# A first weight pass that serves two blocks of a selective-scan layer at once

## The edit

Blocks 0 and 1 become one phase: each of the 80 weight tiles is loaded once, used for both blocks, and stored as bf16. The tails of blocks 0 and 1 both run beside block 2. Block 1's activations take over the buffers of the output-projection and expert weights for that phase, so those are loaded at its end and after it. The first x tile is requested ahead of everything, weight casts are requested one by one behind the norms, and the choice of the expert moves behind the u stage.

```diff
+NPH = NIT - 1
+def blocks(ph):
+    return (0, 1) if ph == 0 else (ph + 1,)
+def unit(it, m):
+    return 2 * m + it if it < 2 else 16 * it + m
 def kind(n):
-    it, i = divmod(n, NT)
-    if it == 0:
+    ph, i = divmod(n, NT)
+    if ph == 0:
         return "stage" if is_a(i) else "cast"
-    if it == 1:
-        return "mem" if is_a(i) else "cast"
-    if it == 2 and 8 <= i < 24 and i % 2 == 1:
-        return "cast"
     return "mem"
 def is_stored(n):
-    it, i = divmod(n, NT)
-    if it == 0:
-        return is_a(i)
-    if it == 1:
-        return i < 24 and not (i >= 8 and i % 2 == 1) or 24 <= i < 56 and i % 2 == 1
-    return it == 2 and 8 <= i < 24 and i % 2 == 1
+    return n < NT
...
-        ud = sb("ud", [128, 16 * NW], BF16)
-        dy = sb("dy", [128, 16 * NW], BF16)
-        xh = sb("xh", [128, 16 * NW], BF16)
+        act = [sb("act%d" % i, [128, 16 * NW], BF16) for i in range(3)]
...
+        wo_lo, wo_hi = wo_sb[:, 0:16 * NW], wo_sb[:, 16 * NW:32 * NW]
+        ud = [act[0], act[1]] + [act[2]] * (NIT - 2)
+        dl = [wo_lo, wo_hi] + [act[0]] * (NIT - 2)
+        xh = [act[2], wf_sb] + [act[1]] * (NIT - 2)
+        yy = [act[0], act[1]] + [act[0]] * (NIT - 2)
+        x0 = [act[2].bitcast(F32), wf_sb.bitcast(F32)]
...
+            for ph in range(NPH):
+                its = blocks(ph)
...
+                if ph == 0:
+                    for m in range(16):
+                        if m in (6, 8, 10, 12):
+                            x_tile(1, (m - 6) // 2)
+                        u_unit(0, m)
+                    for m in range(16):
+                        u_unit(1, m)
+                elif ph == 1:
+                    wo_tile(0, 0)
+                    x_tile(2, 2)
+                    wo_tile(0, 1)
+                    x_tile(2, 3)
+                    wo_tile(0, 2)
+                    wo_tile(0, 3)
+                    for m in range(16):
+                        if m in (3, 8, 13):
+                            h_tile(0, m // 5)
+                        if m in (5, 10, 15):
+                            ff_tile(0, m // 5 - 1)
+                        u_unit(2, m)
...
+                    for b in its:
+                        dt_unit(b, m, n0 + 8 + m)
...
+                    for b in its:
+                        wait_weights(e, n)
+                        a_unit(b, m, n)
+                        wait_weights(e, n + 1)
+                        b_unit(b, m, n + 1)
...
-            for n in range(5):
-                load_cast(n)
-            e.wait_ge(v_c, 1)
+            load_cast(0)
+            e.wait_ge(v_c, 2)
             for t in range(-1, 4):
                 norm(1, x_ord(0, t))
...
+                load_cast(t + 2)
...
+            for i in range(8, NT):
+                load_cast(i)
...
+                if i == 64:
+                    e.wait_ge(pe_b, unit(1, 15) + 1)
+                if i >= 64:
+                    load_wo(i - 64)
...
+            e.wait_ge(pe_c, unit(1, 15) + 1)
+            for k in range(4):
+                load_wf(k)
+            for g in range(4):
+                norm(2, g)
+                norm(3, g)
+                load_wf(4 + g)
...
+            for n in range(NT):
+                i = (n - 18) // 2
+                if n % 2 == 0 and 0 <= i < 16:
+                    if i >= NS:
+                        e.wait_ge(a_wx, i - NS + 1)
+                    e.dma_start(stg[i % NS], wst[24 + 2 * i]).then_inc(ws_in[i % NS], 16)
...
+                store_w(n)
```

More of the change, by code:

```diff
@@ L29, with base, local, units @@
 NS = 3
+NPH = NIT - 1
 XPAIR = [1, 3, 5, 6]
+def blocks(ph):
+    return (0, 1) if ph == 0 else (ph + 1,)
+def base(ph):
+    return 0 if ph == 0 else 16 * (ph + 1)
+def local(it, m):
+    return 2 * m + it if it < 2 else m
+def unit(it, m):
+    return 2 * m + it if it < 2 else 16 * it + m
+def units(ph):
+    return [(m, it) for m in range(16) for it in blocks(ph)]
 def is_a(i):
@@ L63 @@
 OUT_COUNT = []
-for _n in range(NIT * NT):
+for _n in range(NPH * NT):
     CAST_COUNT.append((CAST_COUNT[_n - NR] if _n >= NR else 0) + int(kind(_n) == "cast"))
@@ L83, in wo_bank, with h_bank, ff_bank, u_ring @@
 def wo_bank(it, g):
+    if it == 0:
+        return (2, 4, 6, 0)[g]
+    if it == 1:
+        return 6 * (g % 2)
     return 2 if it == NIT - 1 and g % 2 == 1 else 0
-def ff_bank(it):
+def h_bank(it, g):
+    if it == 0:
+        return 6 if g == 3 else 0
+    if it == 1:
+        return 0
+    return 6 + g % 2
+def ff_bank(it, g):
+    if it == 1 and g == 0:
+        return 6
     return 4 if it == NIT - 1 else 0
 U_BANK = [2, 4, 6]
-DT_BANK = [4, 5, 2, 3]
 A_BANK = [4, 2, 3]
 B_BANK = [6, 7, 5]
-C_BANK = [2, 3, 4]
-Z_BANK = [7, 5, 6]
+def u_ring(it, m):
+    return (16 + m if it == 1 else m) % 3
+def u_bank(it, m):
+    return U_BANK[u_ring(it, m)]
+def dt_bank(it, m):
+    return ([2, 3, 4, 5] if it < 2 else [4, 5, 2, 3])[local(it, m) % 4]
+def c_ring(it, m):
+    return ((29 if it < 2 else 13) + local(it, m)) % 3
 def build_program():
@@ L258, in wait_used @@
         def wait_used(e, n):
-            it, i = divmod(n, NT)
+            ph, i = divmod(n, NT)
+            it = blocks(ph)[-1]
             if i < 8:
@@ L370, in ff_tile, with u_unit @@
                 i.then_inc(pe_ff, 1)
-            e.wait_ge(v_c, 5)
+            def u_unit(it, m):
+                n = (0 if it < 2 else NT * (it - 1)) + m // 2
+                xt = xnT[it % 2][:, :].rearrange("p (k s w) -> p k s w", s=NSEQ, w=W)
+                if m % 2 == 0:
+                    wait_weights(e, n)
+                if m == 0:
+                    e.wait_ge(a_xt, 5 * (it + 1))
+                    if it == NIT - 1:
+                        e.wait_ge(v_c, 7)
+                if it == 2 and m < 3:
+                    e.wait_ge(v_h, 2 * (m + 1))
+                if m >= 3 or it == 1:
+                    e.wait_ge(v_conv, 32 * it + 2 * (m - 3) + 2)
+                b = u_bank(it, m)
+                for k in range(8):
+                    for s in range(NSEQ):
+                        i = e.matmul(bank(b + s)[:, 0:W], wt(n, (m % 2) * 8 + k),
+                                     xt[:, k, s, :], start=(k == 0), stop=(k == 7))
+                i.then_inc(pe_u, 1)
@@ new lines, in dt_unit @@
+            def dt_unit(it, m, n):
+                j = local(it, m)
+                if j >= 4:
+                    e.wait_ge(a_dt, 2 * (unit(it, m) - 4) + 2)
+                elif it < 2:
+                    e.wait_ge(v_conv, 62 if j < 2 else 64)
+                else:
+                    e.wait_ge(v_conv, 32 * it + (28 if j < 2 else 32))
+                for k in range(16):
+                    if m == 0:
+                        e.wait_ge(a_u, 16 * it + k + 1)
+                    i = e.matmul(bank(dt_bank(it, m)), wt(n, k), mt(ud[it], k),
+                                 start=(k == 0), stop=(k == 15))
+                i.then_inc(pe_dt, 1)
@@ new lines, in a_unit @@
+            def a_unit(it, m, n):
+                j = local(it, m)
+                if j == 0:
+                    e.wait_ge(a_dt, 2 * 30 + 2 if it < 2 else 2 * (16 * it + 12) + 2)
+                if j >= 3:
+                    e.wait_ge(v_xs, 2 * (unit(it, m) - 3) + 2)
+                for k in range(16):
+                    if m == 0:
+                        e.wait_ge(a_dt, 2 * unit(it, k) + 2)
+                    i = e.matmul(bank(A_BANK[j % 3]), wt(n, k), mt(dl[it], k),
+                                 start=(k == 0), stop=(k == 15))
+                i.then_inc(pe_a, 1)
@@ new lines, in b_unit @@
+            def b_unit(it, m, n):
+                j = local(it, m)
+                if it == 2 and j == 0:
+                    e.wait_ge(v_h, 16)
+                if it > 2 and j < 2:
+                    e.wait_ge(v_th, 4 * (it - 1) + 3 + j)
+                if j >= 3:
+                    e.wait_ge(v_dbu, unit(it, m) - 2)
+                for k in range(16):
+                    i = e.matmul(bank(B_BANK[j % 3]), wt(n, k), mt(dl[it], k),
+                                 start=(k == 0), stop=(k == 15))
+                i.then_inc(pe_b, 1)
@@ new lines, in c_unit @@
+            def c_unit(it, m, n):
+                j, u = local(it, m), unit(it, m)
+                if j < 3:
+                    e.wait_ge(v_xs, 2 * (base(max(0, it - 1)) + (29 if it < 2 else 13) + j) + 2)
+                else:
+                    e.wait_ge(v_y, u - 2)
+                for k in range(16):
+                    if m == 0:
+                        e.wait_ge(g_xh, unit(it, k) + 1)
+                    i = e.matmul(bank(A_BANK[c_ring(it, m)]), wt(n, k), mt(xh[it], k),
+                                 start=(k == 0), stop=(k == 15))
+                i.then_inc(pe_c, 1)
@@ new lines, in z_unit @@
+            def z_unit(it, m, n):
+                j, u = local(it, m), unit(it, m)
+                xt = xnT[it % 2][:, :].rearrange("p (k s w) -> p k s w", s=NSEQ, w=W)
+                if j < 3:
```

(270 more changed lines are left out.)

439 lines of the change are left out of this document (221 added, 218 removed).

## The program it belongs to

```python
xz = layernorm(x) @ W_in.T;  u, z = split(xz)            # 2048 channels each
u = silu(conv3(u) + conv_b)                              # along time, per channel
A = -exp(A_proj)
delta = softplus(u @ W_dt.T)
delta_A   = exp(delta @ A.T)
delta_B_u = (delta @ B_proj.T) * u
xs_t = delta_A_t * xs_{t-1} + delta_B_u_t                # scan over 2048 steps
ds_t = ds_{t-1} + u_t * xs_t                             # second scan, starts at 1
y = (xs @ C_proj) * z * ds
x = x + layernorm(y @ W_out.T)
idx = argmax(log_softmax(logits) + gumbel(u))            # one expert of eight
x = x + layernorm(layernorm(x) @ W[idx] + b[idx])
```

## The kernel as it stood

| | before |
|---|---|
| time, median of 3 | 2776.87 us (2776.63 to 2779.95) |
| span of the profiled execution, slowest core | 2790.5 us |
| spans of the 8 cores | 2770.6 to 2790.5 us |
| PE busy | 2634.7 us (94%) |
| DVE / ACT / POOL busy | 1228.7 / 600.7 / 406.8 us |
| mean granted clock, slowest core | 0.980 |
| data moved by DMA | 446.05 MB, mean 160 GB/s |

### Its profile

The page is one execution under the profiler, slowest core; times in us unless marked ns, Lnnn a source line. Parts: engine busy times, 40 slices in busy tenths (PEclk is TensorE's granted clock), DMA queues, the critical chain, the costliest instruction groups (busy, mean ns, idle before and its releaser), DMA issues.

```text
span 2790.5 us, 37725 instructions; the slowest of 8 cores (2770.6 to 2790.5 us)
## 1 busy us (share of the span) xinstructions
PE 2634.7 (94%) x13384; PEld 1292.0 (46%) x13384; DVE 1228.7 (44%) x1833; ACT 600.7 (22%) x846; POOL 406.8 (15%) x867
## 2 busy tenths in 40 slices
PE   5798999999977999999999999999999999999996
PEld 4243464444633445444464445544455444644442
DVE  5036361563613545346361653536444463525524
ACT  5322133101430003310133001420024100331001
POOL 2112231221211100011010110111010110101102
PEclk9899999999988999999999999999999999999998
DMA  9999998999699563354624545255533545235430
GB/s 162 212 236 218 191 200 169 241 206 203 128 158 206 188 196 104 108 181 151 196 84 136 175 158 174 84 159 169 186 114 107 168 160 189 94 121 168 150 113 31
DMA packets 119286, 446.05 MB, mean 160 GB/s; under 512 B 14018, under 2 KB 14018, under 8 KB 116672
## 3 DMA queue, kind: packets, MB, share of 16 engines
q1 hardware_dynamic: 95152, 352.92, 39.1%
q0 software_dynamic: 23952, 90.71, 21.8%
HBM read 487.62 MB, written 58.72 MB: 196 GB/s over the span
## 4 chain that ended last, share of the span: by engine, by line
PE 85%; DMA 7%; DVE 3%; issue 1%; another core or an unknown queue 1%; ACT 1%; POOL 1%; SPq 0%; DVEq 0%; ACTq 0%; POOLq 0%
PE ps L452 15%; PE ps L413 14%; PE ps L439 14%; PE ps L429 14%; PE ps L462 8%; PE ps L331 8%; PE ps L395 7%; PE ps L363 4%; DMA wr<-s_w 2%; DMA ffs<-wst 2%; DMA wr<-wst 2%; DMA xh<-x 1%; DVE xs L515 1%; DVE xs L682 1%
## 5 line engine op out<-in xcount | busy, mean ns | idle before, releaser
L413 PE MATMUL ps<-ud,wr 128*128 128x512 bf16 x2048 | 466.2, 385 | 61.4 <-DMA wr<-s_w 28.1
L429 PE MATMUL ps<-dy,wr 128*128 128x512 bf16 x2048 | 466.6, 381 | 19.1 <-DMA wr<-s_w 10.2
L439 PE MATMUL ps<-dy,wr 128*128 128x512 bf16 x2048 | 466.6, 381 | 6.7 <-DMA wr<-s_w 6.7
L452 PE MATMUL ps<-xh,wr 128*128 128x512 bf16 x2048 | 459.5, 379 | 6.8 <-POOL xh L934 6.7
L413 PEld LDWEIGHTS ps<-ud,wr 128*128 128x128 bf16 x2048 | 200.9, 99 | 309.2 <-issue 86.0
L429 PEld LDWEIGHTS ps<-dy,wr 128*128 128x128 bf16 x2048 | 201.0, 98 | 264.7 <-issue 26.3
L439 PEld LDWEIGHTS ps<-dy,wr 128*128 128x128 bf16 x2048 | 201.2, 98 | 251.6 <-issue 12.6
L452 PEld LDWEIGHTS ps<-xh,wr 128*128 128x128 bf16 x2048 | 198.8, 98 | 245.5 <-issue 11.0
L673 DVE TENSOR_TENSOR db<-ps,ud 128x512 f32<-128x512 f32 x128 | 88.2, 689 | 487.2 <-PE ps L439 487.2
L395 PE MATMUL ps<-xnT,wr 128*128 128x258 bf16 x2048 | 235.4, 274 | 1.3 <-ACT xnT L772 1.3
L462 PE MATMUL ps<-xnT,wr 128*128 128x512 bf16 x1024 | 234.0, 380 | 0.0
(11 more groups left out here) (92 smaller groups left out, 1823.9 us busy)
## 6 DMA issues: line engine op xcount, KB each, us to landing
wr<-s_w SPq DMA_DIRECT2D x488, 512.0 KB, 3.9
wr<-wst POOLq DMA_DIRECT2D x136, 512.0 KB, 13.9
s_w<-wr SPq DMA_DIRECT2D x56, 512.0 KB, 13.1
h<-x SPq DMA_DIRECT2D x32, 512.0 KB, 5.7
o<-h SPq DMA_DIRECT2D x32, 512.0 KB, 5.6
x<-x SPq DMA_DIRECT2D x26, 512.0 KB, 5.1
s_w<-wst POOLq DMA_DIRECT2D x24, 512.0 KB, 15.6
h<-wst SPq DMA_DIRECT2D x11, 1024.0 KB, 20.8
```

Source lines behind the costliest of these rows:

```text
L413: i = e.matmul(bank(DT_BANK[m % 4]), wt(n, k), mt(ud, k), start=(k == 0), stop=(k == 15))
L429: i = e.matmul(bank(A_BANK[m % 3]), wt(n, k), mt(dy, k), start=(k == 0), stop=(k == 15))
L439: i = e.matmul(bank(B_BANK[m % 3]), wt(n, k), mt(dy, k), start=(k == 0), stop=(k == 15))
L452: i = e.matmul(bank(C_BANK[m % 3]), wt(n, k), mt(xh, k), start=(k == 0), stop=(k == 15))
```

## Forecast, written ahead of the run

TensorE was taken to bound most of the span, but DMA traffic blocks 0 to 2. Of 134 us excess about 59 stays, so 75 is saved: 2777 - 75 = 2702, say 2700 us, between 2672 and 2735.

## Measured

The edit saved 2.4% of the run time.

The changed kernel takes 2710.53 us (median of 4, 2709.98 to 2713.34) against 2776.87 us (median of 3) for the kernel before on the same chip; the ratio is 0.9764 (0.9748 to 0.9779), so 61 to 70 us are gone.

The account below looks back on a forecast made before the run.

Parts of the forecast that it names:

- TensorE's own work and everything from block 3 on would stay: Whole kernel: TensorE's work unchanged, and everything from block 3 on too; an undisturbed block takes 327.6 us.
- the excess ahead of block 3 was 134 us: Up to 1071.5 us: three blocks and two tails should be 937 us; excess 134, 34 of it before the first projection.
- the sum for all the traffic of blocks 0 and 1: Blocks 0 and 1 before the change: 128 cast tiles and other traffic, estimated 675 us of DMA against 692 elapsed.
- the forecast: Whole kernel: about 59 of the 134 us excess stays, so 75 us saved, 2777 to 2702, say 2700 us.
- the shared weight pass: Paired blocks 0 and 1: 38 MB cast (253 us), 67 MB plain (208 us), 461 us beside 559 us TensorE work.
- The start at 25 us: Before the first projection: 25 us of excess stays, since x comes first.
- 12 us in the first u stages: First u stage: 12 us stays, since its eight casts and stores nearly need its 29 us twice.
- 10 us in C/z: C/z stage: 10 us stays, since weights, stores and wo need about all of its 163 us.
- 12 us in the stacked tails: Stacked tails: 12 us stays, since their expert weights are loaded late.
- The four sizes together: Start, first u stage, C/z and stacked tails: about 59 of the 134 us excess stays.
- The warned-of way to the slow side: Phase 0: eighty stores mixed with casts cut DMA rate by a third, 690 us; with slow tails 2795 us; slower 0.04.
- The other half of the warning: Tails, no longer interleaved with u tiles, wait on VectorE at each step; with the 690 us phase, 2795 us.

## Review

### Why the prediction was right, and where its terms were not

The main cause of the gain is the casting traffic that is gone: 96 of 160 casts of weight tiles (90.71 MB down to 40.38 MB through the casting queue). It had kept the DMA share at 0.96 to 1.03 through blocks 0 and 1, and at 1.03 in the dt stage of block 2 (770 to 885 us). The numbers that show it: with only the casts of blocks 0 and 1 cut down, the old kernel's block 0 fell from 322.3 to 284.3 us and its block 1 from 335.8 to 327.6 us; with only the 24 casts between two DRAM areas left out, block 2 fell from 378.9 to 328.0 us; and with 48 casts between DRAM areas added to the changed kernel, its dt and A/B stages, which had them, grew by 146 us and the kernel became 2.7% slower than before. TensorE's longest waits in block 0 of the old kernel were these, on weight tiles that were being cast and on VectorE:

```profile
PE ps L413 <- DMA wr<-wst: 19.0, 5, 5.5
PE ps L429 <- DVE xs L682: 8.9, 4, 7.3
```

Point by point:

- That TensorE's own work and everything from block 3 on would stay: right, 327.6 us for a block in both.
- That the excess ahead of block 3 was 134 us, put down to the start and to idle TensorE with DMA full and a low clock: the reading was right, and the sum for all the traffic of blocks 0 and 1, 675 us against 692 us elapsed, named the limit. But the 134 us came from the slowest core of one execution. Other cores reached the same point up to 19.5 us earlier, and the median core had 124 us of excess. This term was too large for the timed runs: in the profiled pair the gain up to there is 81 us on the slowest cores and 74 us by the medians, in the timed runs it is 66 us, and the forecast was 75 to 77 us. What the 8 us between 74 and 66 us are is open; the profiled execution was itself 11 to 14 us longer than the timed ones.
- That the shared weight pass would need 461 us of DMA time beside 559 us of TensorE work, and so be bound by TensorE: right, and this is the step on which the gain rests. In the 567.6 us of that phase the casting queue took 41.6% (236 us for 36.85 MB) and the plain queue 34.8% (198 us for 66.83 MB), 434 us.
- The start at 25 us: measured 25.1. That it adds up in full holds only with room behind it. The same start put into the old kernel came 9.8 us earlier and, in the one run there is, left no measurable gain at the end. With the old start put back into the changed kernel it took 2719.2 and 2720.6 us, and 7.3 us were lost up to the third projection: the start is the small part of the gain.
- 12 us in the first u stages, put down to eight casts and their stores: the size was near (68.9 us for about 59 us of matmuls, 10 us), the reason was wrong. DMA stood at 0.75, and the list of TensorE's waits has no load, only 5.5 us of short waits for ScalarE and VectorE. Block 1's norms and transposes run there beside block 0's convolution, so ScalarE is busy 50 of 69 us and VectorE 51. The chain in order of time passes through them between short runs of matmuls:

```profile
40.15 0.74 DVE xs L667
40.98 0.76 DVE xs L670
41.78 0.34 issue
42.22 0.07 issue
42.36 0.30 issue
42.66 1.23 ACT xn L982
43.89 0.25 issue
44.14 0.61 PE ps L351 x8
44.75 1.80 PE ps L465 x16
```

- 10 us in C/z, because weights, stores and output weights would need all of its 163 us: this step failed. The stage took 167.4 us with no wait and DMA at 0.82. Eight groups of 20.8 us are 166.3 us, so the 163 us were short of the bare matmuls by 3 us, and only 1 us was lost. The DMA took 137 us (0.82 of 167.4), not the whole stage.
- 12 us in the stacked tails (those of blocks 0 and 1, both run beside block 2): too small, it was 24.4 us. The first 105 us of that phase hold 16 us in which TensorE was not busy, with the clock at 0.92 and DMA at 0.38, so this is not traffic but order. Its waits over the phase:

```profile
PE ps L420 <- ACT ffs L1026: 7.2, 2, 3.6
PE ps L440 <- DMA wf_sb<-wff,idxT: 5.8, 1, 5.8
PE ps L391 <- ACT ffs L1026: 2.9, 1, 2.9
PE ps L420 <- DVE h L687: 2.2, 1, 2.2
```

  Four of the eight loads of expert weights are issued by GpSimd between the norms, the last at 633.8 us, and the first expert product waits 5.8 us for it. The others are tail steps that wait for the ScalarE or VectorE pass of the tile before. That more even spacing would remove them was not tried.
- The four sizes together, 25 + 12 + 10 + 12 = 59 us of excess left, against 52.7 us measured (25.1 + 3.2 + 24.4): the sum was near by luck, because the errors cancelled. The paired phase was given 12 + 10 = 22 us and had 3.2 us, 19 too much; the tails were 12 too little. The 10 us of the u stages do not contradict the 3.2 us: they are counted against bare matmuls, while the measure for the phase is an undisturbed block, in which TensorE itself stands for 4.3 of 327.6 us (busy 323.3 us), so 8.7 us for two blocks.
- The warned-of way to the slow side, a paired phase of 690 us because stores mixed with casts cut the DMA rate by a third: it did not happen with 80 stores (567.6 us). A phase that long came only with 48 casts more (713.6 us, and a kernel 2.7% slower than before), and there from more DMA work. The other half of the warning, tails that wait for VectorE and ScalarE at each step, happened in part: 12.5 us of such waits beside block 2.

By the Trainium skill, page "HBM Reference", section "Specifications (TRN2)", a core has about 358 GB/s of memory bandwidth when its neighbour streams too. An estimate from the queues here: a cast into SBUF moves 155 GB/s of result and so reads 310 GB/s; a cast from DRAM to DRAM moves 110 GB/s, reads 220 and writes 110, 330 GB/s. Both stay under the page's figure and near each other, which fits a limit at the memory. No run here tells it from a limit in the DMA engines.

### What to carry to other kernels

Price a stage by its DMA time as well as its matmul time, stage by stage, and look for stretches in which DMA share is 1.0 and the clock sinks. In such a stretch a start 9.8 us earlier left no gain at the end. Fewer transfers shorten it, but only down to its matmul time: with 76 casts cut to a sixteenth, an estimated 240 us of DMA time at 3.4 us a cast, the old kernel gained 41 us. Background transfers are not free when ring slots wait for stores: 24 of them in one block cost some 47 us (the kernel without them took 0.9831 of the time). Take the size of a stall from several cores before it goes into a sum: here the slowest core's was 134 us and the median core's 124 us.

### What was not expected of the hardware

- A cast of one tile from DRAM to DRAM took 4.8 us of all 16 DMA engines (229 us for 48, by difference from the changed kernel), one from DRAM into SBUF 3.4 us (260 us for 40.38 MB, 77 tiles' worth).
- With the 48 casts added, the plain transfers of the dt and A/B stages were hit far harder than the casts beside them. The 1 MB loads of A tiles landed in 8.5 us with DMA share 0.65 to 0.93, and in 56 us at 1.0; the half-megabyte stores of those stages went from 5.8 to 47.9 us, so it is not the size of the transfer; casts into SBUF went from 10.0 to 15.0 us only. A full DMA alone does not set the 56 us: in block 0 of the old kernel, also at 1.0, the same A loads landed in 21 us. What makes the difference was not tested.

```profile
wr<-wst POOLq DMA_DIRECT2D x64, 512.0 KB, 14.3
s_x<-wst POOLq DMA_DIRECT2D x48, 512.0 KB, 20.4
h<-wst SPq DMA_DIRECT2D x11, 1024.0 KB, 56.2
ffs<-wst SPq DMA_DIRECT2D x5, 1024.0 KB, 56.8
```

These are issues of that kernel over its whole run: destination and source, queue, count, size, median us to landing.
